# Attention and feed-forward layer on 8 cores: values of the first four row tiles ahead of later turns, first loads chained, query projections of the first chunk placed anew

## The diff under test

- Until tile 3, PE issues values(i) before turn(i+2); before, turn(i+2) came first for every i. From tile 4 on the order is as it was.
- The load of tile 2 starts when tile 1 has landed (before: when the first quarter of Wv had), and that of tile 3 when tile 2 has landed (before: right behind tile 2). Two small constant loads are issued before tile 3 and not before tile 4.
- In the first chunk the fill of a slot is spread over 92% of the slot's estimated cost and not over 75%. In slot 5 it lies in the first 60%, in slot 6 in the last 60%.
- In slot 7 the sum of squares stands ahead of step 4 and not ahead of step 2.

```diff
@@ _tables
-            if k == (4 if n > 8 and n % 8 >= 6 else 2) and n < NSLOT - 1:
+            if k == (4 if n >= 7 and n % 8 >= 6 else 2) and n < NSLOT - 1:
                 items.append(("q", 0))
...
         for c in cost:
             acc += c
-            t.append(round(total * min(1.0, acc / (sum(cost) * (0.75 if qc == 0 else 1.0)))))
+            lo, hi = {5: (0.0, 0.6), 6: (0.4, 1.0)}.get(n, (0.0, 0.92 if qc == 0 else 1.0))
+            t.append(round(total * min(1.0, max(0.0, (acc / sum(cost) - lo) / (hi - lo)))))
@@ sync engine
                 for i in range(1, 32):
-                    if i == 2:
-                        eng.wait_ge(d_wv[0], 16)
-                    elif i == 4:
+                    if i in (2, 3):
+                        eng.wait_ge(d_xr[i - 1], 16)
+                    if i == 3:
                         eng.dma_start(out=gk_sb[:, :], in_=gk).then_inc(d_cst, 16)
                         eng.dma_start(out=gus_sb[:, :], in_=gus).then_inc(d_cst, 16)
-                    elif i == 6:
+                    if i == 6:
                         eng.wait_ge(d_wk[1], 16)
                     load_x(i)
@@ tensor engine
                 for i in range(-2, 32):
-                    if i + 2 < 32:
+                    if 4 <= i < 30:
+                        turn(i + 2)
+                    if i >= 0:
+                        values(i)
+                    if i < 4:
                         turn(i + 2)
                     if i < 0:
                         continue
-                    values(i)
```

## The computation

```python
x = x + attn(layernorm(x))        # attn adds its own input once more
x = x + ffn(layernorm(x))

def attn(x):
    q = rmsnorm((x @ Wq).reshape(b, s, 16, 128))
    k = rmsnorm((x @ Wk).reshape(b, s, 4, 128))
    v = (x @ Wv).reshape(b, s, 4, 128)
    p = softmax(where(causal, q @ k.T * 128 ** -0.5, min))
    return (p @ v).reshape(b, s, 2048) @ Wo + x

def ffn(x):
    gate = silu((x @ fp8(gate_w)) * gate_scale)
    up = (x @ fp8(up_w)) * up_scale
    return ((gate * up) @ fp8(down_w)) * down_scale
```

## Where the time went without the edit

| what | value |
|---|---|
| time, three runs | 3363.75, 3382.36, 3696.33 us; median 3382.36 us |
| the profiled execution | 3392.79 us, its span 3391.3 us (core 5, the slowest) |
| span of the cores | die 0: 3336.6 to 3356.6 us, granted clock 0.994 to 0.996; die 1: 3375.7 to 3391.3 us, 0.981 to 0.985 |
| busy time of the span | PE 97%, ACT 32%, DVE 30%, POOL 8% |
| PE busy, 0 to 60 us | 22.05 us |
| PE busy, 60 to 300 us | 239.73 us |
| PE busy, 1330 to 3391 us (feed-forward) | 2050.39 us |
| PE waiting for ACT xnb (a normalised row tile) | 30.8 us in 3 waits |
| PE waiting for DVE vtok (the copy of values) | 7.2 us in 2 waits, the longest 6.7 us |

### Profiler output for the unedited kernel

One profiled execution on the slowest core, in us unless ns is written; L12 is line 12 of the kernel. 1 busy time (PEld: TensorE's weight loads), 2 busy tenths in 40 slices (PEclk: granted clock), 3 DMA queues, 4 the chain that ended last, 5 costly groups with the idle time before them and its releaser, 6 DMA issues.

```text
span 3391.3 us, 44211 instructions; the slowest of 8 cores (3336.6 to 3391.3 us)
## 1 busy us (share of the span) xinstructions
PE 3284.1 (97%) x16130; PEld 1521.1 (45%) x16130; DVE 1028.4 (30%) x1483; ACT 1076.0 (32%) x1073; POOL 261.5 (8%) x397
## 2 busy tenths in 40 slices
PE   5999899999999999999999999999999999999999
PEld 2554444444444444444444444444444444444444
DVE  4662455566666665210000010111100100001111
ACT  3552777688888897010000000000000000000000
POOL 0000001011101100111100000000000000000000
PEclk9999999899999999999999999999999999999999
DMA  7641456654644425876644454667444444443563
GB/s 201 195 152 34 95 118 140 168 122 103 164 105 111 114 62 125 181 151 90 83 38 38 38 52 99 90 90 100 75 38 38 38 40 40 39 44 39 87 105 69
DMA packets 143936, 314.45 MB, mean 93 GB/s; under 512 B 45808, under 2 KB 45936, under 8 KB 134512
## 3 DMA queue, kind: packets, MB, share of 16 engines
q0 software_dynamic: 42768, 121.75, 33.4%
q1 hardware_dynamic: 100960, 189.87, 18.4%
HBM read 519.29 MB, written 56.62 MB: 170 GB/s over the span
## 4 chain that ended last, share of the span: by engine, by line
PE 90%; DMA 5%; ACT 2%; issue 1%; DVE 1%; SPq 0%; POOL 0%; ACTq 0%; DVEq 0%; POOLq 0%
PE pair L840 20%; PE pair L798 19%; PE pair L810 19%; PE pair L707 7%; PE pair L729 7%; PE pair L668 5%; PE pair L684 4%; PE pair L632 3%; PE pair L620 3%; PE pair L822 1%; DMA wo_sb<-wo 1%; ACT pbuf L1192 1%; DMA xq<-xnq 1%; PE pair L711 1%; PE pair L718 1%
## 5 line engine op out<-in xcount | busy, mean ns | idle before, releaser
L1192 ACT ACTIVATE pbuf<-pair,bias,rall 128x1024 bf16<-128x1024 f32 (+3 forms) x640 | 676.4, 1075 | 157.8 <-PE pair L711 81.8
L798 PE MATMUL pair<-xn,gbuf 128*128 128x512 bf16 x3072 | 678.7, 379 | 0.1
L810 PE MATMUL pair<-xn,ubuf 128*128 128x512 bf16 x3072 | 678.7, 379 | 0.0
L840 PE MATMUL pair<-dbuf,fuse 128*128 128x512 fp8e4 x3072 | 663.4, 379 | 0.0
L1216 ACT ACTIVATE gact<-pair,gus_sb 128x1024 bf16<-128x1024 f32 x96 | 107.0, 1114 | 1568.6 <-PE pair L798 1568.6
L1088 DVE SCALAR_TENSOR_TENSOR fuse<-pair,gus_sb,gact 128x1024 bf16<-128x1024 f32 x96 | 123.3, 1284 | 1178.5 <-PE pair L810 1178.5
L798 PEld LDWEIGHTS pair<-xn,gbuf 128*128 128x128 fp8e4 x3072 | 300.7, 98 | 362.2 <-issue 0.2
L840 PEld LDWEIGHTS pair<-dbuf,fuse 128*128 128x128 bf16 x3072 | 300.6, 98 | 362.5
L810 PEld LDWEIGHTS pair<-xn,ubuf 128*128 128x128 fp8e4 x3072 | 300.3, 98 | 362.7
L707 PE MATMUL pair<-qhat,khat 128*128 128x512 bf16 (+3 forms) x1280 | 366.3, 357 | 15.7 <-ACT pbuf L1192 12.5
L729 PE MATMUL pair<-pbuf,vtok 128*128 128x512 bf16 (+3 forms) x1280 | 351.9, 358 | 14.7 <-ACT avc L1174 14.1
(11 more groups left out here) (101 smaller groups left out, 1815.3 us busy)
## 6 DMA issues: line engine op xcount, KB each, us to landing
xrow<-xr SPq DMA_DIRECT2D x32, 1024.0 KB, 7.7
wq_sb<-wq POOLq DMA_DIRECT2D x32, 1024.0 KB, 9.3
wo_sb<-wob SPq DMA_DIRECT2D x48, 512.0 KB, 8.0
gbuf<-gw POOLq DMA_DIRECT2D x96, 256.0 KB, 5.2
ubuf<-uw POOLq DMA_DIRECT2D x96, 256.0 KB, 7.1
dbuf<-dw POOLq DMA_DIRECT2D x48, 512.0 KB, 9.8
xp<-xr SPq DMA_DIRECT2D x64, 256.0 KB, 4.4
x1d<-x1p SPq DMA_DIRECT2D x64, 256.0 KB, 2.3
```

The costliest lines, as they stand in the source:

```text
L798: last = eng.matmul(bank(b0 + th), gbuf[m % 4].bitcast(FP8)[:, dc * 128:(dc + 1) * 128], xn2[:, 4 * th:4 * th + 4, dc, :], start=dc == 0, ...
L810: last = eng.matmul(bank(b0 + 2 + th), ubuf[m % 4].bitcast(FP8)[:, dc * 128:(dc + 1) * 128], xn2[:, 4 * th:4 * th + 4, dc, :], start=dc == ...
L840: last = eng.matmul(bank(tt), fuse[:, 8 * icb + j, tt * 128:(tt + 1) * 128], dbuf[q % 4].bitcast(FP8)[:, j * 512:(j + 1) * 512], start=icb ...
L1192: eng.activation(out=pbuf[:, r % NP, :, off:512], in_=pair[sg % 2][:, :, off:512], func=AF.Exp, bias=bias[:, kvh:kvh + 1], scale=rall[:, k ...
```

## A guess before measuring

PE was taken to set the time nearly everywhere, so only its idle stretches could be won. Terms of 6, 5 and 2 us sum to 13 us: from the median 3382.36 to 3369 us, lowered to 3362 us, range 3338 to 3384 us.

## On the chip

Change in run time: -0.45%.

The kernel after the change took 3352.46 us (median of 17 runs, the lowest 3345.13), the kernel before 3363.11 us in 17 runs beside it (the lowest 3359.8). The two medians hold all 17 runs of each. The ratio is 0.9955 with a 95% interval of 0.9936 to 0.9974: faster by about 15 us, between 9 and 22. The difference is clear of the noise and small, far within 2%. In some executions of either kernel one die runs at a lower granted clock (times up to 3953 us); ratios and readings here leave those out, and marks and rows of before come from cores 0 to 3, except where core 5 or eight cores are named.

A forecast was written before the change was run, and what follows sets the result against it.

The forecast's parts named there:

- The change of query rows: First chunk, slots 5 and 6: xq reload some 2 us earlier, demand some 6 us later, about 4 us idle back; 6 us won.
- The spread of the projections over 92% of a slot: Other slots of the first chunk: recovers about two thirds of PE's 6.3 us idle between 340 and 410 us; 5 us won.
- The start: Before the keys: tile 2 and Wk land earlier, tile 6 at nearly the same time, values fill idle time; 2 us won.
- this chain through tile 6: At the start: row tile 2 through Wk to tile 6, landing at 54.7 us and releasing tile 3's values and later PE work.
- The level: Whole kernel: three runs of before, 3363.75 to 3696.33 us, median 3382.36 us; the lowest held likelier to be repeated than the highest.
- The way to the other side: First chunk: later fill delays each slot's sum of squares, slot 5's tail idles PE; 2 us in eight slots, about 3390 us.

## Afterwards

### Why the prediction was right, and where it missed

The prediction gave 13 us less, from three terms, and a time of 3362 us in a range of 3338 to 3384 us. Measured were a ratio of 0.9955 (0.9936 to 0.9974), 9 to 22 us less, and a median of 3352.46 us. The range also holds the 3363.11 us of the kernel before, so lying in it says little. What can be judged are the three terms: two came out in size and mechanism, the third had the wrong sign.

**The main cause** is that TensorE's idle time in the first chunk of attention is used: from the copy of slot 0's result to that of slot 7 the kernel before takes 118.0 us, the kernel after 107.0 us. (ACT copies each slot's result out once, and these copies mark the slots.) Two moves of the query projections, the work that fills TensorE's idle time in a slot, bring it in nearly equal parts. With the projections of slot 5 in its first 60% and those of slot 6 in its last 60%, and nothing else, the stretch took 111.9 us; with the spread over 92% of each slot alone 112.4 us; with both and an unchanged start 107.8 us.

**The change of query rows** (the reload of the buffer xq between slots 5 and 6) was put at 6 us won: reload 2 us earlier, demand 6 us later, and about 4 us of idle coming back, as TensorE then has only attention work. Size and mechanism were right: 6.1 us with the two windows alone, and a wait for xq of 3.6 to 5.4 us in the kernel after against 8.8 to 11.3 us before. With the windows alone the reload was issued 1.6 us earlier and the demand came 4.4 us later, not 6. TensorE was idle for 4.3 of the 14.0 us of the stretch that has only attention work. The larger part comes from the later demand: with slot 6's projections moved and those of slot 5 left alone it was 4.5 us. It lays the reload under attention work that ACT paces anyway. The earlier end in slot 5 is the other 1.6 us.

**The spread of the projections over 92% of a slot** instead of 75% was put at 5 us, two thirds of the idle time. With it alone the stretch was 5.6 us shorter. A slot away from the reload fell from 15.0 to 14.0 us with the same work on PE and ACT, and PE's idle time in it from 1.6 to 0.8 us: at 75% the projections ran out and PE waited for ACT until the next slot's scores, for exponentials 8.4 us in 14 waits over the chunk; with the spread alone it was 5.6 us in 7. The wait for xq grew to as much as 13.5 us when the spread was alone, but what was saved in the slots around it paid for that.

**The start** was put at 2 us won, and here the prediction missed: about 2 us were lost. The first matmul of the keys moved from 62.2 us (the kernel with both moves of the projections and an unchanged start) to 64.5 us, the first query projection from 298.8 to 301.0 us. The prediction said that row tile 2 and Wk land earlier but tile 6 at nearly the same time. That came out: on the mean of eight cores tile 2 landed at 23.6 us and not 27.0, the quarter of Wk that tile 6's load waits for at 41.5 us and not 44.0, tile 6 itself at 54.9 us and not 54.0. The step that failed is the next one, that this chain through tile 6 outlasts all else, so that what is done ahead of it is free and only turn 5, 1 us, comes behind it; and the 2 us were given no source. (Values are the matmuls of a tile with Wv, a turn is its 16 transposes.) Chaining the first loads (tile 2 starts when tile 1 has landed, tile 3 when tile 2 has) made tiles 3, 4 and 5 late, as tile 3 now shares the DMA engines with Wk. ACT's step for tile 2 came at 26.3 to 27.1 us and not 29.0 to 30.6 us, that for tile 3 at 39.1 to 42.9 us and not 33.5 to 35.0 us, that for tile 5 at 53.6 us and not 46.1 us on the mean. ACT takes its steps in order, so the turned copy of tile 1 waits for tile 3, and values 1 to 3 come late. ACT of the kernel after, core 0 (start, duration, group, idle before it):

```profile
28.08 2.08 ACT L1137 ACTIVATE xnb<-xrow,nmr,rstd 128x2048 bf16<-128x2048 f32 x1
42.94 0.29 ACT L1114 ACTIVATE rstd<-mv,epsb 128x1 f32<-128x1 f32 x1 [12.78 <-DVE mv L913]
43.32 0.20 ACT L1117 ACTIVATE rstd<-rstd 128x1 f32<-128x1 f32 x1
43.43 1.01 ACT L1131 ACTIVATE xnT<-pair 128x1024 bf16<-128x1024 bf16 x1
```

The chain that ended last, 0 to 60 us, kernel after, core 0 (start, duration, what): tile 5 and no longer tile 6 now releases TensorE, and it does so for the values of tile 2.

```profile
25.56 25.76 DMA xrow<-xr
...
51.42 2.48 DVE bnst L910 x4
...
54.17 0.64 DVE vtok L916
...
54.95 5.08 PE pair L621 x15
```

From there PE of the same core has a backlog before the keys:

```profile
45.06 5.16 PE L621 MATMUL pair<-wv_sb,xnT 128*128 128x512 bf16 x15 [10.55 <-ACT xnT L1131]
50.06 1.06 PE L605 MATMUL pair<-ident,xnb 128*128 128x128 bf16 x16
54.95 5.30 PE L621 MATMUL pair<-wv_sb,xnT 128*128 128x512 bf16 x16 [3.83 <-DVE vtok L916]
60.08 1.06 PE L605 MATMUL pair<-ident,xnb 128*128 128x128 bf16 x16
61.19 3.40 PE L621 MATMUL pair<-wv_sb,xnT 128*128 128x512 bf16 x15
64.43 1.06 PE L605 MATMUL pair<-ident,xnb 128*128 128x128 bf16 x16
65.32 13.98 PE L633 MATMUL pair<-xnT,wk_sb 128*128 128x512 bf16 x64
```

Two values and two turns stand between the last release and the keys, 10.4 us. In the kernel before it was one value and no turn; turns 4 and 5 had been done while PE waited. PE of the kernel before, core 3:

```profile
48.85 1.06 PE L604 MATMUL pair<-ident,xnb 128*128 128x128 bf16 x16
57.11 5.83 PE L620 MATMUL pair<-wv_sb,xnT 128*128 128x512 bf16 x16 [7.20 <-DVE vtok L911]
62.78 13.98 PE L632 MATMUL pair<-xnT,wk_sb 128*128 128x512 bf16 x64
```

With the loads chained alone, turn 4 was done ahead of the release, PE of core 4:

```profile
51.29 1.05 PE L604 MATMUL pair<-ident,xnb 128*128 128x128 bf16 x16 [0.69 <-ACT xnb L1132]
53.77 3.61 PE L620 MATMUL pair<-wv_sb,xnT 128*128 128x512 bf16 x16 [1.43 <-DVE vtok L911]
57.22 1.06 PE L604 MATMUL pair<-ident,xnb 128*128 128x128 bf16 x16
58.13 3.61 PE L620 MATMUL pair<-wv_sb,xnT 128*128 128x512 bf16 x16
61.58 4.70 PE L632 MATMUL pair<-xnT,wk_sb 128*128 128x512 bf16 x21
```

With the loads chained alone the keys began at 62.1 us, with TensorE's new order alone at 63.0, before at 62.8 (all eight cores), with both at 64.5: neither costs anything worth naming by itself, and both together do. From the copy of tile 0's values, which releases values 2, to the keys it is 9.3 us with the loads chained alone and 11.1 us in the kernel after, on the mean of eight cores. Of these 1.8 us the new order accounts for 0.9 by the turn that it moves behind the release. The rest lies in values 2 itself: ahead of it PE idles 4.8 us and not 1.5 us, as no turn breaks up the wait, and its 16 matmuls took 5 to 6 us on seven of eight cores; with the loads chained alone they took 3.6 us on five of eight. That is the clock: the same matmuls take 3.6 us at full clock. The shares are read from the traces, and no run isolates them.

**The level.** The time was forecast from three runs whose median was 3382.36 us, and the level of before was taken as about 3375 us; 17 runs give 3363.11 us. This is why a change of 13 us was within the measured 9 to 22 us while 3362 us lies 9.5 us above the measured median. That the sum of 13 us came so close is in part luck: its third term had the wrong sign, 4 us off, and by the traces the feed-forward part began 10 us earlier.

**The way to the other side**, 2 us more in each slot by a late sum of squares and by slot 5's emptied end, did not come. Between 325 and 450 us core 0, with both moves of the projections and an unchanged start, waits 0.7 us for an exponential ahead of sums of this kind and 0.3 us for a result of them. Slot 5's emptied end does leave 4.3 us of idle time, but under the reload, where PE waited before.

### What to carry to other kernels

Where one engine's filler work hides another engine's pace, spread it to the end of each slot as far as the next slot's needs allow. Where a buffer must be reloaded between two users, look how far the demand can be moved and how far the release: each microsecond of either was worth about one here (demand 4.4 us later, 4.5 us won; release 1.8 us earlier, 1.6 us won), as long as other work is there to put in between. A load that is made to wait so that another lands sooner moves the wait to its own consumer: follow every in-order engine behind both, not only the last link of the old chain. And two reorderings that cost nothing alone can cost together, when one moves the release and the other what stands behind it.

### What the runs showed of the hardware

A long wait of TensorE costs more than its length. The granted clock was 1.00 in the slots away from the reload and 0.80 in the 26.1 us that hold the 8.8 us wait for xq in the kernel before. With the spread over 92% alone it was 0.77 in the 29.5 us with the 13.5 us wait, and in the kernel after 0.91 in the 18.4 us with the 3.7 us wait. In the kernel before, PE was busy for 15.66 us in the stretch with the wait and for 13.3 us in a slot away from it with as many matmuls, 2.3 us more for the same work. Four 512-column matmuls right behind that wait took 1.86 us, near the 1.7 us that 2048 columns are at 1.2 GHz; elsewhere in the same chunk, at a granted clock of 1.00 (2.4 GHz), four of them took 1.03 us. The Trainium skill, TensorE: Matmul & The Clock Gate, What's actually happening, names these two rates, the slower one as the idle state; the traces agree.

A load that starts beside another stream takes long: in the kernel after, row tile 3 of 1 MB was asked for at 24.6 us, right behind the first piece of Wk. On core 0 it had landed at 40.0 us and was ready for ACT at 42.9 us, while the DMA share was 0.99 to 1.01 and 218 to 234 GB/s were moved. Tile 1, beside the start of Wv, had landed 10.2 us after its issue. The Trainium skill, DMA: Bandwidth & Descriptors, Queues, rings and completion order, says that each DMA engine takes turns between the queues it has work for, packet by packet; the late tile 3 fits that, though no run here isolates it.
